# Loading expert offsets into TensorE's registers without the run-time range check

## The diff under test

The load of the offsets is told to leave out the run-time check that each loaded value lies between 0 and (NE - 1) * UNIT. The text that is given is only a reason, kept in the source; the same values are loaded at the same places, and nothing else changes.

```diff
                 blocks = range(2 * n, min(2 * (n + AHEAD), BLOCKS))
                 _, values = nc.values_load_multi_w_load_instructions(
                     blk_i[0:1, blocks.start:blocks.stop], engines=[mybir.EngineType.PE], min_val=0,
-                    max_val=(NE - 1) * UNIT)
+                    max_val=(NE - 1) * UNIT,
+                    skip_runtime_bounds_check_because="dve_places ends with the minimum of NE - 1 and a sum of flags")
                 expert_at.update(zip(blocks, values))
```

## The program it belongs to

```python
x_flat = hm.reshape(b * l, d)
scores = softmax(x_flat @ gate_w)
top_scores, top_idx = top_k(scores, 2)
top_scores = top_scores / sum(top_scores)
g = silu(einsum('td,edi->tei', x_flat, w1))
u = einsum('td,edi->tei', x_flat, w3)
expert_outs = einsum('tei,eid->ted', g * u, w2)
selected = expert_outs[tok, top_idx]          # only two of the eight are used
moe_out = sum(selected * top_scores[..., None], axis=1)
```

## The kernel as it stood

| | |
|---|---|
| time, median of 3 runs | 814.76 us (812.33 to 818.93) |
| profiled execution: its time, its span | 816.92 us, 815.2 us |
| busy over the span: TensorE, weight loads, VectorE, ScalarE, GpSimd | 90%, 71%, 69%, 47%, 42% |
| granted TensorE clock, mean of the span | 0.966 of full |
| chain that ended last, by engine | TensorE 65%, VectorE 19%, ScalarE 5%, issue 5%, GpSimd 3% |
| TensorE busy of 10 us, in 570:580, 580:590, 590:600 | 9.37, 9.95, 8.20 |
| the same in 600:610, 610:620, 620:630, 630:640, 640:650 | 10.00, 8.29, 8.69, 8.89, 10.00 |
| granted clock in these eight stretches | 1.00, 0.83, 0.94, 0.89, 1.00, 1.00, 1.00, 1.00 |

### One profiled run, no edit

The page is one execution under the profiler, slowest core; times in us unless marked ns, Lnnn a source line. Parts: engine busy times, 40 slices in busy tenths (PEclk is TensorE's granted clock), DMA queues, the critical chain, the costliest instruction groups (busy, mean ns, idle before and its releaser), DMA issues.

```text
span 815.2 us, 13985 instructions
## 1 busy us (share of the span) xinstructions
PE 735.3 (90%) x5093; PEld 575.9 (71%) x5093; DVE 562.8 (69%) x1173; ACT 381.7 (47%) x732; POOL 345.9 (42%) x337
## 2 busy tenths in 40 slices
PE   4789998999998999999899989799988988979996
PEld 2578772788874488877268768527988967768885
DVE  7766984475797457698647699656654678787755
ACT  4245137444325743513844431474455656444553
POOL 5354134263233525323425448542041568463624
PEclk9999998999998999999899999999999999999998
DMA  5902001001100100200100042200566621101000
GB/s 190 314 34 76 1 3 57 1 1 35 39 2 3 57 1 1 73 1 4 56 2 1 16 166 87 85 1 16 164 221 193 187 85 34 52 27 33 1 27 27
DMA packets 32195, 48.35 MB, mean 59 GB/s; under 512 B 3648, under 2 KB 26752, under 8 KB 31872
## 3 DMA queue, kind: packets, MB, share of 16 engines
q1 hardware_dynamic: 28048, 38.18, 14.5%
q0 software_dynamic: 3072, 8.39, 3.3%
q10 hardware_dynamic: 1008, 0.88, 0.3%
HBM read 27.32 MB, written 19.92 MB: 58 GB/s over the span
## 4 chain that ended last, share of the span: by engine, by line
PE 65%; DVE 19%; ACT 5%; issue 5%; POOL 3%; DMA 1%; POOLq 0%; SPq 0%; DVEq 0%; ACTq 0%
PE PS L546 40%; PE PS L1943 5%; PE PS L1908 4%; PE PS L1929 3%; ACT union L1457 2%; PE PS L2072 2%; PE PS L1906 2%; PE PS L2049 2%; DVE acc L651 1%; DVE hl L1800 1%; PE PS L1893 1%; DVE mx L1714 1%; PE PS L984 1%; DVE turned L1676 1%; DVE xn L1138 1%
## 5 line engine op out<-in xcount | busy, mean ns | idle before, releaser
L642 POOL TENSOR_TENSOR hid_l<-hid_t,hid_h 128x512 fp32r<-128x512 f32 x64 | 89.0, 1390 | 210.5 <-ACT hid_h L632 210.4
L546 PE MATMUL PS<-xTh,Wh 128*128 128x512 f32 x256 | 112.4, 439 | 2.4 <-ACT hid_t L626 1.7
L1714 DVE TENSOR_REDUCE mx<-PS 128x1 f32<-128x384 f32 (+3 forms) x176 | 102.6, 633 | 12.8 <-PE PS L1908 12.3
L632 ACT ACTIVATE hid_h<-hid_t 128x512 fp32r<-128x512 f32 x64 | 40.4, 631 | 141.8 <-DVE hid_t L637 141.8
L546 PE MATMUL PS<-xTh,Wl 128*128 128x512 f32 x256 | 103.2, 403 | 0.0
L546 PE MATMUL PS<-xTl,Wh 128*128 128x512 f32 x256 | 102.7, 401 | 0.0
L637 DVE TENSOR_TENSOR hid_t<-hid_t,PS 128x512 f32<-128x512 f32 x64 | 43.8, 684 | 62.6 <-PE PS L546 62.1
L626 ACT ACTIVATE hid_t<-PS 128x512 f32<-128x512 f32 x64 | 37.9, 592 | 92.0 <-PE PS L546 92.0
L546 PE MATMUL PS<-Wh,hid_h 128*128 128x256 f32 x256 | 77.6, 303 | 2.4 <-POOL hid_l L642 2.4
L1457 ACT ACTIVATE union<-PS 128x512 f32<-128x512 f32 (+1 forms) x144 | 67.9, 569 | 20.0 <-PE PS L1929 19.6
L546 PE MATMUL PS<-Wl,hid_h 128*128 128x256 f32 x256 | 72.4, 283 | 0.0
(11 more groups left out here) (317 smaller groups left out, 1968.5 us busy)
## 6 DMA issues: line engine op xcount, KB each, us to landing
wraw<-w_ffn_dram SPq DMA_DIRECT2D x8, 768.0 KB, 5.1
wraw<-x_sort SPq DMA_DIRECT2D x24, 256.0 KB, 3.2
y_sort<-oTs SPq DMA_DIRECT2D x24, 256.0 KB, 2.6
x_sort<-oTs SPq DMA_DIRECT2D x1, 4096.0 KB, 15.9
unit_raw<-w_moe_dram SPq DMA_DIRECT2D x1, 3072.0 KB, 11.7
acc<-x_dram SPq DMA_DIRECT2D x4, 512.0 KB, 7.3
x_sort<-oTs SPq DMA_DIRECT2D x1, 2048.0 KB, 21.5
out_dram<-yout SPq DMA_DIRECT2D x4, 512.0 KB, 2.9
```

What stands on the lines that cost most here:

```text
L546: ins = eng.matmul(psum, lhs, rhs, start=first and n == 0, stop=last and n == 3 * len(pairs) - 1)
L632: eng.activation(hid_h[n % 2][m][:, :], hid_t[h % 2][:, :], ACT.Copy).then_inc(XS["hi_done"], 1)
L642: eng.tensor_tensor(hid_l[n % 2][m][:, :], hid_t[h % 2][:, :], hid_h[n % 2][m][:, :].bitcast(F32), ALU.subtract).then_inc(XS["lo_done"], 1)
L1714: emptied(dve.tensor_reduce(mx[:, t, h:h + len(heads)], bank[:, 0:len(heads) * w].rearrange("p (j q) -> p j q", q=w), AX.X, ALU.max), RING ...
```

## Forecast, written ahead of the run

TensorE, busy nearly all the time in the sorted-expert stage, was taken to set the time: 5.9 us of gaps there plus 0.8 us at the first load, 6.7 us off 814.8, gives 808.1 us, range 804.5 to 812.0.

## Measured

New time over old: 0.9887, so faster.

The changed kernel takes 804.81 us (median of 4 runs, 803.92 to 806.87) against 814.24 us for the kernel before in the same comparison: a ratio of 0.9887, with a 95% interval of 0.9860 to 0.9915. That is 9.4 us less, with an interval of 6.9 to 11.4 us. The point predicted was 808.1 us, in a range of 804.5 to 812.0 us; the measured time lies 0.3 us inside its lower end.

What follows compares the result with a forecast made beforehand.

Steps and rivals of the forecast that it cites:

- the side that was given 0.32: Whole kernel: faster by over 1%, chance 0.32, against 0.65 for within 1% and 0.03 for slower.
- the register operation belongs to the check: Offset loads on TensorE's queue: the 146 ns register operations are half of the check, so the change leaves the load alone.
- the four gaps of the sorted stage: TensorE idle before step H's first transposes, 1.80, 1.71, 1.31 and 1.11 us; nearly all of the 5.9 us should go.
- the stop at the first load: Stop at 524.7 us, TensorE idle 2.13 us; ScalarE paces that stretch, so only 0.5 to 1 us saved.
- the clock regained in the stage: Clock dip after the gap at 596 us in the sorted stage: if it also goes, a microsecond or two more saved.
- The other side: Denser TensorE work gets its lower clock in more stretches, about 1.7 us each, five times: about 816.5 us; slower 0.03.

## Review

### Why the prediction was right, and what it sized wrongly

**The forecast and the outcome.** The prediction was 808.1 us, 6.7 us less than before, with a range of 804.5 to 812.0 us, and it gave 0.65 to a change within 1%. The kernel took 804.81 us, 9.4 us less: the direction and most of the places of the gain were right, but the time lies only 0.3 us inside the range, and the gain of 1.1% (interval 0.85 to 1.4%) falls on the side that was given 0.32.

**The cause.** The run-time check of eight loaded offsets held TensorE's own queue for 2.3 us behind a load of 0.6 us: the last of the eight assertions starts at 597.4 us, and the next matmul at 597.56 us. Only what the matmuls already queued did not cover cost time, and after two of these gaps a stretch of slow matmuls as well. The removal of both is the gain, 9.4 us of 814 by the medians. With all 48 checks kept, but two at a time between matmuls instead of eight in a row, the kernel took 805.9 us against 804.8 us without any; with each value checked twice at the load it took 833.0 us. So it is the uninterrupted stop, not the checks and not the 96 instructions, that cost the time.

The Trainium skill, "Perfetto Trace Analysis", section "Per-instruction lifecycle: what the profiler-reported window actually captures", says that for an instruction which only the sequencer executes the next one is fetched after it has executed and pushed its update, and that the profile shows the execution alone. The trace agrees: in one check of eight values the eight register operations of 146 ns and eight assertions of 18 ns sum to 1.3 us of shown time, but last from 595.1 to 597.4 us.

**Right: the register operation belongs to the check.** The prediction took the register operation of 146 ns for half of the check and expected only the loads to stay. In the trace of the changed kernel the line holds six loads (median 0.6 us) and nothing else.

**Right: the four gaps of the sorted stage go.** The prediction put 5.9 us on four idle times of TensorE ahead of the transposes, blamed the queue although the profile named VectorE as the releaser, and had them vanish. They vanished, and with the check left out of the first load alone they stayed, 5.9 us in four waits. From the last wait for GpSimd in the last attention (550.31 us in the kernel before) to the first product with `w2T` in the second layer (668.94 us) the changed kernel needs 111.97 us against 118.63 us: 6.7 us less. That this is near 5.9 us is partly chance: about 1.7 us of clock came on top, and against it stand 1.3 us lost behind the stage and a new wait of 0.79 us for VectorE at its end; the rest was not itemised. The kernel that checks each value twice, with these four gaps longer by 2.2 us each, confirms that the queue was what held the transposes; there the profile itself names the issue and no engine.

**Wrong in size: the stop at the first load.** The prediction gave the stop in the last attention 0.5 to 1 us, as ScalarE was taken to pace that stretch from full banks. It was worth 3.53 us: the stretch takes 26.11 us with the check and 22.58 us without it, and 26.09 and 22.57 us in the two kernels that keep the check there alone or leave it out there alone. This is the main term by which the sum was 6.7 us where the traces show 3.53 + 6.66 = 10.2 us. Two things were missed. The stop pushed the first product with the values out: 529.13 - 524.20 = 4.93 us behind the first scores instead of 526.59 - 523.14 = 3.45 us, 1.5 us. And with TensorE's idle time of 2.13 us came nearly six microseconds of work at the lower of its two clocks, 1.2 instead of 2.4 GHz (granted 0.50), where the same stretch is granted 1.00 when there is no such gap. In the kernel before (us, busy of each engine, granted clock, DMA) the clock fell inside the gap, which lasts from 525.72 to 527.85 us:

```profile
526.00:528.00 2.00, 0.15 (x1) 0.13 (x2) 0.00 (x0) 1.84 (x5) 0.64 (x1) 0.77 0.29 97
528.00:530.00 2.00, 2.00 (x11) 0.66 (x11) 0.00 (x0) 1.51 (x3) 0.63 (x1) 0.50 0.00 0
530.00:532.00 2.00, 2.00 (x16) 0.55 (x12) 0.28 (x1) 0.35 (x1) 0.63 (x1) 0.50 0.03 8
532.00:534.00 2.00, 2.00 (x11) 0.43 (x4) 1.24 (x2) 0.62 (x2) 1.35 (x1) 0.52 0.00 0
```

ScalarE then waited for TensorE, not the other way about; its timeline in the kernel before (the bracket is its idle time):

```profile
528.39 0.49 ACT L1457 ACTIVATE union<-PS 128x384 f32<-128x384 f32 x1 [0.55 <-PE PS L1929]
...
531.65 0.60 ACT L1457 ACTIVATE union<-PS 128x512 f32<-128x512 f32 x1 [1.75 <-PE PS L1929]
533.63 3.60 ACT L1457 ACTIVATE union<-PS 128x512 f32<-128x512 f32 x8 [1.38 <-PE PS L1929]
```

The wait of 0.55 us at 528 us has the size that the prediction gave the stop. The other two, 3.1 us, are those behind the slow matmuls; they already stood in the trace of the kernel before. The remaining 3.53 - 1.48 = 2.05 us of the stretch is put down to the clock: the slow groups were 1.94, 1.51 and 1.47 us long and are 1.06, 0.85 and 1.04 us now, 2.0 us less for these three. The loss ends where the clock is back: from 529.13 to the group of products at 536.95 us the kernel before needs 7.82 us, and the changed kernel 5.75 us (526.59 to 532.34); from there to the end of the stretch both need 13.4 us.

The Trainium skill, "TensorE: Matmul & The Clock Gate", "Part 1: The HAM clock gate", says that the clock follows how busy the array has been of late, and is halved after idleness. In the last attention the traces agree: 0.50 behind gaps of 2.13 us (two profiles) and 4.41 us (each value checked twice), and 1.00 behind one of 0.41 us and behind none. Elsewhere a gap does not decide it: in the kernel before the clock fell behind the gap of 1.80 us in the sorted stage but not behind the one of 1.71 us, and at 582 to 584 us it was 0.50 with no gap ahead of it. No run here kept the gap and took the lower clock away, so the split of the 3.5 us into gap and clock is a reading, while the 3.5 us is measured.

**Came, but left out of the sum: the clock regained in the stage.** As an upside of a microsecond or two the prediction named the slow stretch that followed the gap at 596 us. It is gone, in the changed kernel and in both others that have no such stop in the stage. First the kernel before, then the one with the check kept at the first load alone (us, busy of each engine, granted clock, DMA):

```profile
598.90:602.20 3.30, 3.30 (x18) 3.30 (x17) 1.73 (x7) 1.56 (x4) 1.28 (x1) 0.50 0.48 158
```

```profile
595.00:605.00 10.00, 10.00 (x88) 10.00 (x87) 8.13 (x28) 6.83 (x16) 5.55 (x5) 1.00 0.78 263
```

Those 3.3 us at half the clock are an estimated 1.7 us of the time. But the changed kernel has a slow stretch at the head of the second layer that the kernel before has not:

```profile
645.70:648.70 3.00, 3.00 (x7) 2.42 (x8) 2.79 (x7) 0.07 (x1) 2.61 (x6) 0.50 0.28 87
```

The head of the second layer took 19.33 us instead of 18.04 us, so 1.3 us of what the stage gained was given back. The kernel that kept the checks and spread them had no such stretch, with a head of 18.03 us, and stage and head took 111.34 us. TensorE's gap ahead of that place is 1.62 us in all six profiles, and in four of them no slow stretch follows, so what brings it was not settled.

**The other side did not come.** The prediction's way to a slower kernel was that denser work would bring more slow stretches in the stage, up to 816.5 us. The granted clock of the stage was 0.98 after and 0.97 before. It was with longer stops that it fell: 0.93 with each value checked twice.

**What the times alone can tell.** With the check kept at the first load alone the kernel took 809.6 us, with it kept at the other five 811.2 us, against 814.0 us for the kernel before; the intervals, 1.4 to 6.7 and 1.0 to 6.1 us less, are wider than what they were to separate. In the six profiles the last attention began anywhere from 519.2 to 524.4 us, before any load of offsets. The stretches cut by common events carry the verdict, from one profile of each kernel: with the stop at the first load the last attention takes 26.09 and 26.11 us, without it 22.57 to 22.58 us; stage and head take 118.63 and 118.78 us with the stops there, 111.34 to 111.97 us without them.

### What to carry to other kernels

Register work in an engine's queue costs what of it the queued work does not cover, so look for idle time of the engine right behind such instructions, even where the profile names another releaser, and add the gaps, not the instructions. Where the check must stay, spread it: two checks at a time showed no cost here (805.9 against 804.8 us), where eight in a row left a gap of 1.1 to 2.1 us at five of six loads. And a gap of two microseconds in TensorE can cost as much again in the clock behind it (2.05 us behind the gap of 2.13 us), so read the granted clock of the stretch that follows before giving it the price of the gap alone.

### What the runs showed of the hardware

A range check of one loaded value occupies TensorE's queue for about 2.3 / 8 = 0.29 us, though its two instructions show 146 + 18 ns; the load of all eight values takes 0.6 us in most cases, and up to 1.07 us. At the full clock the matmuls queued ahead covered the first 595.8 - 594.5 = 1.3 us of one stop in the sorted stage, and 1.8 to 2.0 us of three others (637.0 - 635.0 = 2.0 us of the last). A stop that fell into a stretch at the lower clock (582 to 584 us, granted 0.50) was covered wholly by the slow matmuls.
